# Layer 0's output projections moved from the routing stage into the attention stage, with four query tiles to a loop turn

## The chip, the core and the metric

The kernel runs on one core of a Trainium2 chip, as one program launched once. A core has five engines that run side by side, each through its own instruction list in order: TensorE (PE in the profile; PEld is its weight load), VectorE (DVE), ScalarE (ACT), GpSimd (POOL) and SyncE (SP), which here only issues DMAs. They wait for each other on semaphores. The metric is the time of one execution on the device in microseconds (us), lower is better.

## What is computed

Two transformer layers on x of shape 4 x 1024 x 256, all in float32. What matters here is layer 0:

```python
xn = layernorm(x)
# sparse attention, 16 heads of 16: only the 16 largest scores of a row are kept, the rest count as 0
q, k, v = heads(xn @ Wq + bq), heads(xn @ Wk + bk), heads(xn @ Wv + bv)
s = softmax(keep_top_16(q @ k.T / sqrt(16)))
attn = concat(s @ v) @ Wo + bo
# dense attention, 4 query heads of 64 on one compressed key/value head, on rmsnorm(xn)
X = xn + concat(softmax(q2 @ Kc.T / 8) @ Vc) @ Wo2.T
nx = rmsnorm(X) * g2
# router: 8 experts, the best two of each row; shared expert on every row
ffn = X + shared(nx) + sum_of_two_experts(nx)
x = x + attn + ffn
```

Layer 1 has the same outline (an attention, eight experts, the best two of each row) and is not touched.

## The kernel before, in words

The program is a row of stages with a barrier of all engines between them: `project0` (name prefix `pj_`, layernorm and the projections of layer 0), `attend` (`at_`), `route0` (`rt_`), the experts of layer 0 (`moe`, `e_`), `project1` (`p_`), the experts of layer 1, `attend1` (`a_`). The change touches `attend` and `route0`.

`attend` works on 32 tiles of 128 query rows (8 in each of the 4 batches). A tile has 20 units: in each of 4 groups four sparse heads and one dense head, so every fifth unit is dense. A unit is a 128 x 1024 matrix of scores and passes these steps: PE multiplies (`scores`, lines 643 and 645), ACT copies the scores out (`copy`, 718), DVE finds the eight largest (775), the negative of the row's maximum (798), replaces them (799) and finds the next eight (807); DVE masks 288 of the columns (786) and POOL the other 736 (847, 850); ACT takes the exponential with its row sum (`exp`, 729); PE transposes (`turn`, 655), ACT copies the transposed weights (`copy_turned`, 740), PE multiplies with the values (`outputs`, 678). A dense unit skips the search: DVE takes one maximum (794).

The order on each engine is written by hand. `long_ticks` (line 100) writes, for every engine alike, a program of steps k = 0, 1, 2, ..., and at step k it puts each function of that engine's list for unit k minus its lag. The lists are

```python
PE    [(0, scores), (6, turn), (9, outputs1), (8, outputs0), (10, turn_back)]
ACT   [(0, copy), (5, exp), (6, copy_turned), (9, outputs_out), (13, store)]
DVE   [(0, first_eight), (1, threshold), (0, without), (1, mask), (10, divide)]
```

so the engines hold to one rhythm, and a name of step k is used below for all of them, counted from a tile's first unit. A loop turn is `U = 2 * TU` = 40 units, two tiles. Per batch the first turn is written out apart and the other three are one loop body that is run three times (`Fori(1, rounds)`, line 118); the outer loop (line 130) runs three times. At the end of a tile (step 28 to 32) come four functions. `outputs_out` (748, 749) copies the two output banks to `at_oT`, still transposed and not divided by the row sums. `turn_back` (698) transposes them back to query rows: six transposes, into `at_pT`, the very PSUM banks that `turn` fills for every unit. `divide` (814, 818, 822) takes the reciprocals of the sums and multiplies by them on the way out of `at_pT`; only then may PE's next `turn` write there. `store` (757) issues two DMAs to `scr_o0` and `scr_o1`. SP loads q2 for each tile and fills a part of `scr_xs` with zeros (610).

`route0` works on 8 blocks of 512 rows. PE transposes the loaded outputs of both attentions (`turn_o`, 1140) and multiplies them by Wo2 (`first`, 1154) and Wo (1175); DVE adds the results to xn (1287) and x (1307, 1308, 1321); then come the rms norm (`nx`, 1300), the router's logits (911), the softmax and the choice of two experts (`Slots.choose`, 946 to 958), the row numbers in the sorted buffer (`Slots.place`, 967 to 976), the shared expert (1164, 1177). POOL splits one expert's weights per block (1364 to 1368), fetches the next ones (1360) and, when DVE has the row numbers (976), scatters the block's rows to `scr_xs` in eight indirect DMAs (1014). Three buffers of `nx` go round: `norm` of block i waits until the scatters of block i-3 have landed.

## Time and profile before

| | us |
|---|---|
| median of 3 runs | 3738.91 (3735.26 to 3739.15) |
| the profiled execution | 3736.99 |
| its span, from the first to the last instruction | 3735.2 |
| DVE busy | 2903.6 (78%) |
| PE busy | 2950.5 (79%) |
| ACT busy | 2403.5 (64%) |
| POOL busy | 2429.0 (65%) |
| mean granted TensorE clock | 0.895 of full speed |

The page of the profile gives busy times over the whole span, a row of digits for each engine in 40 equal slices of 93.4 us, and groups of instructions by line with what ended the idle time before them. The attention stage lies between 161 and 2509 us, the routing stage between 2509 and 2746 us.

### The profile page before, as it was taken

How to read it: one execution, taken by the hardware profiler on the slowest of the kernel's cores; microseconds unless marked ns; L12 is line 12 of the kernel's file. 1: busy time of each engine (PE TensorE's matmuls, PEld its weight loads, DVE VectorE, ACT ScalarE, POOL GpSimd, SP SyncE). 2: the span in 40 equal slices, each digit the busy share in tenths (PEclk: the TensorE clock that was granted, in tenths of full speed). 3: DMA queues.
4: the chain of work that ended last, by engine and by line, in shares of the span. 5: the costliest groups of instructions: out<-in, count | busy, mean ns of one | idle time of the engine just before them, and what ended most of it. 6: DMA issues, size and time to landing. Idle time of an engine off the chain costs nothing. (4 is left out here: it accounts for less than half of the span.)

```text
span 3735.2 us, 79330 instructions
## 1 busy us (share of the span) xinstructions
PE 2950.5 (79%) x22624; PEld 2046.3 (55%) x22625; DVE 2903.6 (78%) x5191; ACT 2403.5 (64%) x4110; POOL 2429.0 (65%) x1422
## 2 busy tenths in 40 slices
PE   8778777787777777777777877777989857699899
PEld 5455544554555455445555545456767644588566
DVE  5599999999999999999999999965633355455444
ACT  3288888888888888888888888863434423122111
POOL 3488888888888888888888888864610056800221
PEclk9888898888989898898888889888999978899999
DMA  6910100410010320001231000114522255522332
GB/s 217 220 33 24 38 22 24 85 46 23 24 38 23 67 66 22 22 25 38 47 70 38 21 22 24 38 42 164 175 79 84 85 203 196 171 67 67 127 118 90
DMA packets 233445, 278.80 MB, mean 75 GB/s; under 512 B 29012, under 2 KB 198740, under 8 KB 232788
## 3 DMA queue, kind: packets, MB, share of 16 engines
q1 hardware_dynamic: 202866, 214.31, 19.8%
q0 software_dynamic: 16384, 48.25, 3.8%
q10 hardware_dynamic: 13794, 11.43, 0.9%
q8 instruction: 186, 3.05, 0.4%
q14 instruction: 215, 1.76, 0.2%
HBM read 136.03 MB, written 137.89 MB: 73 GB/s over the span
## 5 line engine op out<-in xcount | busy, mean ns | idle before, releaser
L847 POOL TENSOR_SCALAR at_w<-at_sb,at_m 128x736 f32<-128x736 f32 x512 | 1113.4, 2175 | 287.8 <-DVE at_m L807 224.8
L655 PE MATMUL at_pT<-ident,at_w 128*128 128x128 f32 x5120 | 816.7, 310 | 460.8 <-ACT at_wT L740 305.8
L655 PEld LDWEIGHTS at_pT<-ident,at_w 128*128 128x128 f32 x5120 | 654.3, 158 | 812.1 <-ACT at_wT L740 484.2
L850 POOL TENSOR_TENSOR at_w<-at_w,at_sb 128x736 f32<-128x736 f32 x512 | 896.7, 1751 | 42.7
L718 ACT ACTIVATE at_sb<-at_pS 128x1024 f32<-128x1024 f32 x640 | 677.3, 1059 | 213.8 <-PE at_pS L645 144.9
L740 ACT ACTIVATE at_wT<-at_pT 128x512 f32<-128x512 f32 x1280 | 718.1, 633 | 124.2 <-PE at_pT L655 124.2
L775 DVE MAX8 at_m<-at_sb 128x8 f32<-128x1024 f32 x512 | 624.7, 1220 | 71.1 <-ACT at_sb L718 57.9
L807 DVE MAX8 at_m<-at_cut 128x8 f32<-128x1024 f32 x512 | 620.3, 1211 | 0.0
L799 DVE MATCH_REPLACE8 at_cut<-at_m,at_sb 128x1024 f32<-128x1024 f32 x512 | 618.8, 1209 | 0.0
L729 ACT ACTIVATE at_w<-at_w,at_negm 128x1024 f32<-128x1024 f32 x512 | 606.3, 1184 | 3.5 <-POOLq L842 2.8
L645 PE MATMUL at_pS<-st_k,st_q 96*128 96x512 bf16 x1024 | 350.2, 428 | 33.0 <-issue 26.9
L678 PE MATMUL at_pO<-at_wT,at_v 128*32 128x128 f32 x8192 | 316.1, 302 | 0.0
L1958 POOL DMA_INDIRECT a_got<-scr_ys,py x64 | 60.8, 950 | 350.2 <-POOLq L59 228.6
L786 DVE SCALAR_TENSOR_TENSOR at_w<-at_sb,at_m 128x288 f32<-128x288 f32 x512 | 276.9, 541 | 0.0
L678 PEld LDWEIGHTS at_pO<-at_wT,at_v 128*32 128x32 f32 x8192 | 236.6, 121 | 57.9 <-issue 52.9
L643 PE MATMUL at_pS<-at_kc,at_q 64*128 64x512 f32 x512 | 255.3, 619 | 12.0 <-DMA at_kc<-scr_kcT 12.0
L1511 PE MATMUL e_pH<-w,e_xT 128*128 x864 | 241.6, 415 | 12.9 <-POOL w L1468 6.1
L1732 POOL DMA_INDIRECT p_got<-scr_ys,py x64 | 61.0, 954 | 275.2 <-POOLq L59 251.8
L1511 PEld LDWEIGHTS e_pH<-w,e_xT 128*128 128x128 f32 x864 | 156.2, 191 | 63.4 <-issue 32.7
L1533 PE MATMUL e_pY<-w,e_hT 128*128 x1296 | 189.6, 291 | 0.5 <-issue 0.3
L1533 PEld LDWEIGHTS e_pY<-w,e_hT 128*128 128x128 f32 x1296 | 163.4, 189 | 2.0 <-issue 1.1
L729 ACT ACTIVATE at_w<-at_sb,at_negm,rs 128x1024 f32<-128x1024 f32 x128 | 161.7, 1263 | 0.0
(264 smaller groups left out, 3800.2 us busy)
## 6 DMA issues: line engine op xcount, KB each, us to landing
scr_xs<-at_zero SPq DMA_DIRECT2D x28, 1408.0 KB, 5.9
e_xb<-scr_xs SPq DMA_DIRECT2D x144, 128.0 KB, 2.0
scr_ys<-e_yb SPq DMA_DIRECT2D x144, 128.0 KB, 1.7
st_q<-scr_qP SPq DMA_DIRECT2D x96, 128.0 KB, 4.8
st_k<-scr_kP SPq DMA_DIRECT2D x96, 128.0 KB, 6.8
scr_o<-at_o ACTq DMA_DIRECT2D x64, 128.0 KB, 1.8
rt_o<-scr_o SPq DMA_DIRECT2D x16, 512.0 KB, 4.7
e_raw<-in_e_w POOLq DMA_DIRECT2D x16, 512.0 KB, 4.8
```

Source lines behind the costliest of these rows:

```text
L655: m = e.transpose(pT[:, j, (c % 4) * P:(c % 4 + 1) * P], w[:, u % R, c * P:(c + 1) * P], ident[:])
L678: m = e.matmul(out, vals, wT[:, slot, c * P:(c + 1) * P], start=(c == 0), stop=(c == QT - 1), skip_group_check=True)
L718: e.activation(sb[:, u % R, :], pS[:, u % 2, :], ACT.Copy).then_inc(copied, 1)
L729: e.activation(w[:, u % R, :], (sb if dense(u) else w)[:, u % R, :], ACT.Exp, bias=negm[:, u % R:u % R + 1], scale=rs2[:, bass.ds(tile(bi, ...
L740: e.activation(wT[:, u % RT, j * BANK:(j + 1) * BANK], pT[:, j, :], ACT.Copy).then_inc(pT_free[j], 1)
L775: e.max(m8[:, z, 0:8], sb[:, z, :]).then_inc(dve, 1)
L799: e.match_replace(cut[:, order(u), :], m8[:, z, 0:8], sb[:, z, :], NEG).then_inc(dve, 1)
L807: e.max(m8[:, z, 8:16], cut[:, order(u), :]).then_inc(thr_ok, 1)
L847: e.tensor_scalar(w[:, z, CUT:], sb[:, z, CUT:], m8[:, z, TOPK - 1:TOPK], None, ALU.is_ge).then_inc(pmask, 1)
L850: e.tensor_tensor(w[:, z, CUT:], w[:, z, CUT:], sb[:, z, CUT:], ALU.mult).then_inc(pmask, 1)
L1511: m = e.matmul(pH[j][:], xT[:, j, px, c, :], w1[:, pw, bass.ds(x, 1), c, :].rearrange("p x f -> p (x f)"), start=(i == 0 and c == 0), stop ...
L1533: m = e.matmul(pY[j][:], hT[:, j, ph, f, :], w2[:, pw, bass.ds(x, 1), f, :].rearrange("p x d -> p (x d)"), start=(f == 0 and i == 0), stop ...
```

## The change

The projections by Wo and Wo2, the biases and the sums with xn and x leave `route0`; `attend` makes them for each tile and stores two rows of results, `x1` = xn + dense part (the X of the reference) and `sum` = X's projection of the sparse heads with the bias, plus x. What it does in detail:

- A loop turn has four tiles (`AT_ONCE = 4`), so 80 units, and a batch two turns. The loop body is run once for each batch.
- The outputs stay transposed, since a product with Wo wants them so. In place of transposing them back, the reciprocals are brought to their layout: `invert` (DVE, lag 7) takes the reciprocals of the 20 sums, `widen` (ACT, lag 8) spreads them to 128 x 768 in `rwide`, `spread_out` (PE, lag 10) multiplies that by the identity into `at_pT` (six plain products), and `divide` (DVE, lag 9, before it was 10) multiplies `oT` by `at_pT`, in place.
- `project` (PE, lags 12, 14 and 15) multiplies in three pieces: identity by xn and Wo2 by the dense part (three products of 128 x 256), identity by x and two of Wo (three), the other two of Wo (two). They go to `pX`, an unused half of an output bank; `take0` and `take1` (ACT, lags 13 and 16) copy it out, `store` (lag 17) stores it, `load_x` (lag 17) loads xn and x of the next tile, two more DMAs.
- `rwide` and the rows to be stored share a buffer, `ends`; the fill of zeros has a narrower source and so pieces of 512 bytes instead of 1 KB.
- ACT waits for POOL's memsets at the start of the stage and issues six DMAs for the weights ahead of its first copy.
- `route0` starts from `x1` and `sum`. `turn_o`, `first`, the wo products of `out`, `add_first` and the addition of bo are gone; the order of the rest is new, as the last two loops of the diff show (PE's, then DVE's).

```diff
-ROUNDS = QT // 2
+AT_ONCE = 4
+ROUNDS = QT // AT_ONCE
...
-            def turn_back(bi, r, u, phase):
+            def spread_out(bi, r, u, phase):
+                if u % TU != TU - 1:
+                    return
+                t, before = tile(bi, r, u), pT_uses(bi, r, u, phase)
+                e.wait_ge(widened, t + 1)
+                for j in range(2):
+                    e.wait_ge(pT_free[j], before + 1)
+                    for g in range((GROUPS, 2)[j]):
+                        m = e.matmul(pT[:, j, g * P:(g + 1) * P], rwide[:, GROUPS * j + g, :], ident[:],
+                                     start=True, stop=True)
+                m.then_inc(spread, 1)
+
+            def project(bi, r, u, phase, part):
...
+                if part == 0:
+                    e.wait_ge(o_ok, t + 1)
+                    e.wait_ge(xt_in, 32 * (t + 1))
+                if part < 2:
+                    e.wait_ge(taken, 2 * t + part + 1)
+                    e.matmul(pX, ident[:], xt[:, part, :], start=True, stop=False, skip_group_check=True)
+                if part == 0:
+                    for c in range(CH):
+                        m = e.matmul(pX, oT[1][:, c * P:(c + 1) * P], wo2[:, c, :], start=False, stop=(c == CH - 1),
+                                     skip_group_check=True)
+                    m.then_inc(proj, 1)
+                for g in ((), (0, 1), (2, 3))[part]:
+                    m = e.matmul(pX, oT[0][:, g * P:(g + 1) * P], wide[:, g, :], start=False, stop=(g == GROUPS - 1),
+                                 skip_group_check=True)
...
-            long_ticks(e, BATCH, ROUNDS, U, [(0, scores), (6, turn), (9, outputs1), (8, outputs0), (10, turn_back)])
+            long_ticks(e, BATCH, ROUNDS, U, [(0, scores), (6, turn), (9, outputs1), (8, outputs0), (10, spread_out),
+                                              (12, project0), (14, project1), (15, project2)])
...
+            e.wait_ge(pad, 1)
+            for j in range(GROUP):
+                src = I["wo"].rearrange("(g j d) n -> j d g n", g=GROUPS, j=GROUP)[j]
+                e.dma_start(wide[WIDE * j:WIDE * j + HD0], src).then_inc(wo_in, 16)
+            e.dma_start(wo2[:], chunked(I["wo2"])).then_inc(wo_in, 16)
+            e.dma_start(wide[P - HD0:P - HD0 + 1, GROUPS - 1, :], I["bo"].unsqueeze(0)).then_inc(wo_in, 16)
...
+            def widen(bi, r, u, phase):
+                if u % TU != TU - 1:
+                    return
+                t = tile(bi, r, u)
+                e.wait_ge(inverted, t + 1 + 2)
+                e.wait_ge(spread, t + 1)
+                e.wait_ge(stored, 32 * (t + 1))
+                rb = rsum[:, u // TU % 2, :].rearrange("p (b u) -> p b u", u=BLKU)
+                e.activation(rwide[:, 0:GROUPS, :].rearrange("p b (j d) -> p b j d", j=GROUP),
+                             rb[:, :, 0:GROUP].unsqueeze(3).to_broadcast([P, GROUPS, GROUP, WIDE]), ACT.Copy)
+                e.activation(rwide[:, GROUPS:, :].rearrange("p g (j d) -> p (g j) d", j=2),
+                             rb[:, :, GROUP].unsqueeze(2).to_broadcast([P, HEADS1, HD1]), ACT.Copy).then_inc(widened, 1)
...
+            long_ticks(e, BATCH, ROUNDS, U, [(0, copy), (5, exp), (6, copy_turned), (8, widen), (9, outputs_out), (13, take0), (16, take1), (17, store),
+                                              (17, load_x)])
...
+            def invert(bi, r, u, phase):
+                if u % TU != TU - 1:
+                    return
+                e.wait_ge(exped, unit(bi, r, u) + 1 + R)
+                e.reciprocal(rsum[:, u // TU % 2, :], sums[:, u // TU % 2, :]).then_inc(inverted, 1)
+
             def divide(bi, r, u, phase):
...
+                t = tile(bi, r, u)
+                e.wait_ge(oT_ok, t + 1 + 1)
+                e.wait_ge(spread, t + 1 + 1)
+                for j, n in enumerate((BANK, 2 * P)):
+                    e.tensor_tensor(oT[j][:], oT[j][:], pT[:, j, 0:n], ALU.mult).then_inc(pT_free[j], 1)
...
-            long_ticks(e, BATCH, ROUNDS, U, [(0, first_eight), (1, threshold), (0, without), (1, mask), (10, divide)])
+            long_ticks(e, BATCH, ROUNDS, U, [(0, first_eight), (1, threshold), (0, without), (1, mask), (7, invert), (9, divide)])
...
             for i in range(BLOCKS):
...
+                turn(i)
+                if i:
+                    slots.rank(e, i - 1)
+                    if i == 1:
+                        e.wait_ge(shared_in, 32)
+                    hidden(i - 1, 0)
+                e.wait_ge(evac, CH * (i + 1))
                 slots.logits(e, i, nxT[:, i % 2], wr)
...
                 if i:
                     hidden(i - 1, 1)
                     out(i - 1)
...
             for i in range(BLOCKS):
+                if i:
+                    slots.place(e, step, i - 1)
+                    multiply(i - 1, 0)
                 slots.shift(e, step, i)
                 if i + 1 < BLOCKS:
+                    norm(i + 1)
                 if i:
                     multiply(i - 1, 1)
+                slots.choose(e, step, i)
                 if i + 1 < BLOCKS:
                     sum_up(i + 1)
+                if i + 2 < BLOCKS:
+                    variance(i + 2)
                 if i:
                     add_out(i - 1)
```

How it moves instructions, at the two places that the prediction speaks of. First VectorE at the end of a tile, inside the loop body of `attend`: the end of step 29 and the start of step 30. Before:

```order
L794 TENSOR_REDUCE at_m<-at_sb 128x1
L779 ISA
L786 SCALAR_TENSOR_TENSOR at_w<-at_sb,at_m 128x288
L813 REGISTER_ALU
L814 RECIPROCAL at_rsum<-at_sums 128x20
L815 ISA
L818 TENSOR_TENSOR at_o<-at_pT,at_rsum 128x256
L822 TENSOR_TENSOR at_o<-at_pT,at_rsum 128x256
L827 ISA
L773 REGISTER_ALU
L775 MAX at_m<-at_sb 128x8
```

Now the same engine at the end of step 28 and the start of step 29 (line 893 is 807 of before, 880 is 794, 872 is 786):

```order
L882 ISA
L884 TENSOR_SCALAR at_negm<-at_m 128x1
L885 MATCH_REPLACE at_cut<-at_m,at_sb 128x1024
L865 ISA
L872 SCALAR_TENSOR_TENSOR at_w<-at_sb,at_m 128x288
L905 REGISTER_ALU
L908 TENSOR_TENSOR at_oT<-at_oT,at_pT 128x512
L908 TENSOR_TENSOR at_oT<-at_oT,at_pT 128x256
L910 ISA
L891 REGISTER_ALU
L893 MAX at_m<-at_cut 128x8
L878 REGISTER_ALU
```

The two multiplications stand one step sooner, the first is twice as wide, and the reciprocal is gone from there: it stands two steps up in this list, behind the mask of step 26.

Then ScalarE from step 27 into step 28, in the same loop body. Before:

```order
L740 ACTIVATE at_wT<-at_pT 128x512 x2
L746 REGISTER_ALU
L748 ACTIVATE at_oT<-at_pO 128x512
L749 ACTIVATE at_oT<-at_pO 128x256
L714 REGISTER_ALU
L716 ISA
L718 ACTIVATE at_sb<-at_pS 128x1024
```

These are the end of step 28 and the start of step 29. Now, from the end of step 27 to the end of step 28:

```order
L793 ACTIVATE at_wT<-at_pT 128x512 x2
L808 REGISTER_ALU
L810 REGISTER_ALU
L812 ACTIVATE at_ends<-at_rsum 128x512
L814 ACTIVATE at_ends<-at_rsum 128x256
L767 REGISTER_ALU
L769 ISA
L771 ACTIVATE at_sb<-at_pS 128x1024
L776 REGISTER_ALU
L782 ACTIVATE at_w,at_sums<-at_w,at_negm 128x1024
L792 REGISTER_ALU
L793 ACTIVATE at_wT<-at_pT 128x512 x2
L799 REGISTER_ALU
L801 ACTIVATE at_oT<-at_pO 128x512
```

`widen` (812, 814) stands ahead of the copy of step 28, and with it everything that ACT does from there on stands behind DVE's reciprocal. `outputs_out` (801) follows behind the copy of the transposed weights, as before.

## Rows read from the trace of the kernel before

**Rows 1.** The page's second part, VectorE: busy tenths in 40 slices of 93.4 us.
```profile
DVE  5599999999999999999999999965633355455444
```
**Rows 2.** Waits of VectorE, 300 to 2400 us: us in total, times, longest.
```profile
DVE at_m L775 <- ACT at_sb L718: 45.9, 38, 4.0
```
**Rows 3.** VectorE's timeline at a tile's end: start, duration, [idle before <-releaser].
```profile
989.11 1.22 DVE L775 MAX8 at_m<-at_sb 128x8 f32<-128x1024 f32 x1
...
996.98 1.22 DVE L807 MAX8 at_m<-at_cut 128x8 f32<-128x1024 f32 x1
...
999.78 0.27 DVE L814 RECIPROCAL at_rsum<-at_sums 128x20 f32<-128x20 f32 x1
1000.15 0.42 DVE L818 TENSOR_TENSOR at_o<-at_pT,at_rsum 128x256 f32<-128x256 f32 x1
...
1001.23 1.23 DVE L775 MAX8 at_m<-at_sb 128x8 f32<-128x1024 f32 x1 [0.32 <-DVE at_o L822]
...
1004.80 1.23 DVE L775 MAX8 at_m<-at_sb 128x8 f32<-128x1024 f32 x1 [0.72 <-ACT at_sb L718]
```
**Rows 4.** ScalarE's timeline over the same tile's end.
```profile
988.06 1.14 ACT L729 ACTIVATE at_w<-at_w,at_negm 128x1024 f32<-128x1024 f32 x1
...
989.19 1.07 ACT L740 ACTIVATE at_wT<-at_pT 128x512 f32<-128x512 f32 x2
990.15 0.61 ACT L748 ACTIVATE at_oT<-at_pO 128x512 f32<-128x512 f32 x1
...
990.95 1.02 ACT L718 ACTIVATE at_sb<-at_pS 128x1024 f32<-128x1024 f32 x1
991.87 1.23 ACT L729 ACTIVATE at_w<-at_sb,at_negm,rs 128x1024 f32<-128x1024 f32 x1
```
**Rows 5.** TensorE's timeline behind the tile's end and at the next loop turn's start.
```profile
1000.63 1.97 PE L655 MATMUL at_pT<-ident,at_w 128*128 128x128 f32 x8 [5.54 <-DVE at_o L818]
...
1033.74 0.94 PE L645 MATMUL at_pS<-st_k,st_q 96*128 96x512 bf16 x2 [2.77 <-issue]
```
**Rows 6.** VectorE's timeline: the first and the last start of a repeated turn.
```profile
456.57 1.23 DVE L775 MAX8 at_m<-at_sb 128x8 f32<-128x1024 f32 x1 [3.96 <-ACT at_sb L718]
...
2346.78 1.23 DVE L775 MAX8 at_m<-at_sb 128x8 f32<-128x1024 f32 x1 [2.62 <-ACT at_sb L718]
```
**Rows 7.** SyncE's queue: first load of the routing stage, first load of the experts.
```profile
2509.54 0.40 SPq L1100 DMA_DIRECT2D rt_o<-scr_o  x1
...
2745.90 0.36 SPq L1432 DMA_DIRECT2D e_xb<-scr_xs  x1
```
**Rows 8.** Stretch 2657 to 2681: us, busy PE, PEld, DVE, ACT, POOL, PEclk, DMA, GB/s.
```profile
2657.00:2681.00 24.00, 22.60 (x112) 17.14 (x111) 15.67 (x43) 10.49 (x22) 14.92 (x15) 1.00 0.55 187
```
**Rows 9.** TensorE's timeline in the routing stage: transposes, eight records of a projection.
```profile
2606.92 1.04 PE L1140 MATMUL rt_pT<-ident,rt_nx 128*128 128x128 f32 x8
...
2616.21 1.89 PE L1154 MATMUL rt_pA<-rt_wo,rt_oT 128*128 128x256 f32 x8
```
**Rows 10.** GpSimd's timeline in the routing stage: the first scatter, then one block.
```profile
2557.44 1.16 POOL L1014 DMA_INDIRECT scr_xs<-rt_nx,pos  x1 [31.01 <-DVE pos L976]
...
2605.06 1.24 POOL L1014 DMA_INDIRECT scr_xs<-rt_nx,pos  x1 [6.56 <-DVE pos L976]
...
2616.98 2.35 POOL L1367 TENSOR_TENSOR w<-rt_raw,w 128x1024 fp32r<-128x1024 f32 x1
...
2620.87 1.54 POOL L1360 DMA_DIRECT2D rt_raw<-in_e_w  x2 [0.30 <-POOL w L1368]
2628.96 1.24 POOL L1014 DMA_INDIRECT scr_xs<-rt_nx,pos  x1 [6.55 <-DVE pos L976]
```
**Rows 11.** VectorE's timeline in the routing stage; the last two are one instruction, two blocks.
```profile
2596.00 0.68 DVE L1287 TENSOR_TENSOR rt_xn<-rt_xn,rt_pA 128x512 f32<-128x512 f32 x1
...
2617.09 2.29 DVE L958 TENSOR_TENSOR rt_g_both<-oh 128x32 f32<-128x32 f32 x1
...
2708.90 0.19 DVE L958 TENSOR_TENSOR rt_g_both<-oh 128x32 f32<-128x32 f32 x1
```

More of the change, by code:

```diff
@@ L494, in attend @@
         TU = GROUPS * BLKU
-        U = 2 * TU
+        U = AT_ONCE * TU
         BU = QT * TU
@@ L510, in attend @@
         rsum = s.sb("rsum", [P, 2, TU])
-        oT = s.sb("oT", [P, 2, BANK])
-        o = [s.sb(f"o{j}", [P, 2, DIM]) for j in range(2)]
+        oT = [s.sb(f"oT{j}", [P, n]) for j, n in enumerate((BANK, 2 * P))]
+        wide = s.sb("wide", [P, GROUPS, DIM])
+        wo2 = s.sb("wo2", [P, CH, DIM])
+        xt = s.sb("xt", [P, 2, DIM])
+        ends = s.sb("ends", [P, (GROUPS + 2) * P])
+        rwide, o = ends[:].rearrange("p (g q) -> p g q", q=P), ends[:, 0:2 * DIM]
         pS = s.ps("pS", [P, 2, SEQ])
@@ L528, in attend @@
         oT_ok = s.sem("oT_ok")
-        back = s.sem("back")
-        divided = s.sem("divided")
+        inverted = s.sem("inverted")
+        widened = s.sem("widened")
+        spread = s.sem("spread")
         o_ok = s.sem("o_ok")
-        stored = [s.sem(f"stored{j}") for j in range(2)]
+        proj = s.sem("proj")
+        taken = s.sem("taken")
+        wo_in = s.sem("wo_in")
+        xt_in = s.sem("xt_in")
+        stored = s.sem("stored")
         dve = s.sem("dve")
@@ L624, in _ @@
             e.sem_inc(av, GR)
-            e.sem_inc(back, 1)
+            e.sem_inc(proj, 1)
+            e.sem_inc(spread, 1)
             def scores(bi, r, u, phase):
@@ L692, in turn_back, with project0, project1, project2 @@
                 t = tile(bi, r, u)
-                before = pT_uses(bi, r, u, phase)
-                e.wait_ge(oT_ok, t + 1 + 1)
-                for j in range(2):
-                    e.wait_ge(pT_free[j], before + 1)
-                    for g in range((GROUPS, 2)[j]):
-                        m = e.transpose(pT[:, j, g * P:(g + 1) * P], oT[:, j, g * P:(g + 1) * P], ident[:])
-                m.then_inc(back, 1)
-            long_ticks(e, BATCH, ROUNDS, U, [(0, scores), (6, turn), (9, outputs1), (8, outputs0), (10, turn_back)])
+                if part == 0:
+                    if phase == "first" and u < TU:
+                        e.wait_ge(wo_in, 16 * (GROUP + 2))
+                    e.wait_ge(o_ok, t + 1)
[11 more added lines that the diff above has]
+                                 skip_group_check=True)
+                if part == 2:
+                    m.then_inc(proj, 1)
+            def project0(bi, r, u, phase):
+                project(bi, r, u, phase, 0)
+            def project1(bi, r, u, phase):
+                project(bi, r, u, phase, 1)
+            def project2(bi, r, u, phase):
+                project(bi, r, u, phase, 2)
+            long_ticks(e, BATCH, ROUNDS, U, [(0, scores), (6, turn), (9, outputs1), (8, outputs0), (10, spread_out),
+                                              (12, project0), (14, project1), (15, project2)])
         @b.scalar
@@ L754, in store @@
                 t = tile(bi, r, u)
-                e.wait_ge(o_ok, t + 1 + 2)
-                for j in range(2):
-                    e.dma_start(scr[f"o{j}"].rearrange("(t p) d -> p t d", p=P)[:, bass.ds(t, 1), :],
-                                o[j][:, u // TU].unsqueeze(1)).then_inc(stored[u // TU], 16)
-            long_ticks(e, BATCH, ROUNDS, U, [(0, copy), (5, exp), (6, copy_turned), (9, outputs_out), (13, store)])
-            for j in range(2):
-                e.wait_ge(stored[j], 32 * (BATCH * ROUNDS + 1))
+                e.wait_ge(taken, 2 * t + 2 + 1)
+                for j, name in enumerate(("x1", "sum")):
+                    e.dma_start(tiled(scr[name], t, 1), o[:, j * DIM:(j + 1) * DIM].unsqueeze(1)).then_inc(stored, 16)
+            long_ticks(e, BATCH, ROUNDS, U, [(0, copy), (5, exp), (6, copy_turned), (8, widen), (9, outputs_out), (13, take0), (16, take1), (17, store),
+                                              (17, load_x)])
+            e.wait_ge(stored, 32 * (TILES + 1))
         @b.vector
@@ L1049, in route0 @@
         ms, vs, sd, rs = (s.sb(n, [P, BT]) for n in ("ms", "vs", "sd", "rs"))
-        oT = [s.sb(f"oT{j}", [P, CH, BLK]) for j in range(2)]
         nxT = s.sb("nxT", [P, 2, CH, BLK])
@@ L1212, in _ @@
         def _(e):
-            for j in (1, 0):
-                e.dma_start(wo[j][:], chunked(I[("wo", "wo2")[j]])).then_inc(wo_in[j], 16)
             for dst, src in consts:
                 e.dma_start(dst, src).then_inc(loaded, 16)
-            def take(name, i, dst):
-                for c in range(CH):
-                    e.wait_ge(turned, CH * use[name, i] + c + 1)
-                    e.activation(dst[:, c, :], pT[:, c, :], ACT.Copy).then_inc(evac, 1)
+            for dst, src in zip((ws1, ws2), expert_weights(I, 0, 0, FF0)):
+                e.dma_start(dst[:], src).then_inc(shared_in, 16)
             def take_nx(i):
```

243 lines of the change are left out of this document (80 added, 163 removed).

## The prediction, as put on record before the changed kernel was timed

> **What bounds the kernel now.** I read the page's busy slices first: VectorE stands at nine tenths or more from the third slice to the 26th, the whole attention stage [rows 1]. Its waits say how little is left there: 45.9 us of 2100 go to scores that ScalarE has not yet copied, in 38 places [rows 2]. So in `attend` time is what VectorE does and the few waits that end at its search. They lie in two kinds of place. At a tile's end, from the reciprocal at 999.78 to the next search at 1001.23, 1.45 us pass without a search, and 0.72 us more are waited one step later: 2.17 us a tile [rows 3]. And where a loop body starts again VectorE waits 2.1 to 4.0 us [rows 6] (first and last of the eight starts of the inner loop), since every engine jumps there and scores come late; TensorE shows 2.77 us put down to issue at such a place [rows 5]. The other engines have room: TensorE waits 5.54 us at each tile's end for the division [rows 5].
>
> The routing stage lasts from 2509.54 to 2745.90, 236.4 us [rows 7]. One block takes 23.9 us (scatters from 2605.06 to 2628.96) [rows 10]. TensorE is busy 22.60 of 24 us there at full clock, VectorE 15.67, GpSimd waits 6.55 for VectorE's row numbers [rows 8, 10]: TensorE bounds it.
>
> **The change, part by part.** Base: the profiled execution, 3736.99 us, 1.9 below the median of 3738.91. The result is read against the median, so 1.9 is added at the end.
>
> *Loop starts.* With four tiles a turn a batch has two turns, the first written out and the other a body run once. The eight inner starts go; the two of the outer loop stay. Eight stalls between 2.12 and 3.96 us with a mean of 2.75, read like the two in rows 6, make **-22 us**. That a body run once pays nothing at its end is assumed here (a rival below). Bounds: 0 and -24.
>
> *The tile's end on VectorE.* Removed: the 2.17 us above, with the reciprocal, two multiplications and the late copy. Added: a reciprocal two steps sooner, 0.27; two multiplications of 512 and 256 columns. From the old 1.45 I take off the 0.37 from the reciprocal to the first multiplication and add 0.68 - 0.42 = 0.26 for the wider one (a 512-column product with one operand in PSUM takes 0.68) [rows 11]: 1.34. Together 1.6 us, if the operands are there. Are they? The new chain runs through all engines. The reciprocal stands where VectorE's search starts at 989.11, and ends at 989.4. ScalarE's `widen` waits for it: 0.9 us (estimate: as `outputs_out` from 990.15 to 990.95, 0.80, and a little for the broadcast), to 990.35. Behind it on ScalarE stand one after the other, by starts in rows 4: copy 0.92 (990.95 to 991.87), sparse exp 1.13 (988.06 to 989.19), two copies of turned weights 0.96 (to 990.15), `outputs_out` 0.80, copy 0.92, dense exp 1.23. That is 5.96: at 996.3 the turned copies of the next unit start, and the first, about 0.6, frees the bank for `spread_out`. TensorE's six products of 128 columns follow. A product of 256 columns costs 1.89 / 4, about 0.44, by starts 0.43 (eight records are four products) [rows 9], so one of 128 columns 0.215 and six 1.3 at full clock, 2.6 at half. The divide can thus start at 998.4 or 999.7 with 0.2 for two semaphores. VectorE, whose work from 989.11 to 996.98 is unchanged and 0.2 longer by the reciprocal, arrives at 997.2 [rows 3]. It waits **1.2 us at full clock, 2.5 at half**.
>
> Which clock? After 5.54 us idle eight transposes take 1.97 us, where such eight take 1.04 at full clock [rows 5, 9]; so a gap of that size costs the clock. Before the spread TensorE will have idled about 2 and then nearly 3 us around one turn of eight transposes, while ScalarE is held by `widen`. The shorter gap of 2.77 in rows 5 is followed by scores at 0.94 us the pair, which I read as half clock too. I take half. The Trainium skill, "TensorE: Matmul & The Clock Gate", Part 4 (PE-mode transpose), says that transposes do not count as busy time toward the clock; by it the turn just before the spread would not lift the clock and the tile's end would cost the larger figure, while if transposes count like products it would cost the smaller one; rows 5 fit the first but cannot tell.
>
> So a tile's end becomes 1.6 + 2.5 = 4.1 against 2.17: +1.9 us, times 31 tiles **+59 us** (+0.6 and +20 at full clock). Bounds: below, no wait at all, -0.6 x 31 = -18, if ScalarE catches up; above, 4 us a tile where the chain slips a step.
>
> *`project`, the takes, stores and loads.* TensorE gets eight products of 128x256, 3.4 us a tile at 0.43 each, and loses six transposes, 0.9. ScalarE gets two copies and two more DMA issues (0.40 each where SyncE issues) [rows 7]. All lie beside VectorE's searches, covered by TensorE's 5.54 us and by ScalarE's lead: **0**, the cover's loss is the third rival. Stage start: a wait for wider memsets and six issues at 0.40 stand ahead of the first copy, **+2 us** (0 to 5). Stage end: behind the last division come 3.4 us of products and a copy before the store, **+4 us** (2 to 7).
>
> *The routing stage.* TensorE loses per block the transposes of the outputs, 2 x 1.04, `first`, 2 x 1.89, and eight products by Wo, 3.4 [rows 9]: 22.60 - 9.3 = 13.3 us left. VectorE loses two sums of 0.68 and one with the bias: about 13. GpSimd loses nothing: from its first scatter, 2605.06, to the end of the splits, 2620.87, 15.81, and 1.53 for the next fetches [rows 10] is 17.34 us. So **GpSimd becomes the bound**, 17.34 us a block against 23.9. The first row numbers came at 2557.44, 47.9 us into the stage, since block 0's outputs had to be turned and multiplied first; now I expect them at about 26.6 (loads, norm, turn, logits, choice, rank). The end: 26.6 + 7 x 17.34 + 10.2 for the last scatters + 4 for landing and barrier = 162; with a little contention 163 against 236.4, **-73 us**. Bounds: if one block takes 16 us by overlap -82; if TensorE's and VectorE's chain binds at 20, -54.
>
> Sum: 3737.0 - 22 + 59 + 2 + 4 - 73 = 3707, and with 1.9 **3709 us**.
>
> **Rivals.**
> *The spread at full clock.* For it: idle time before the spread is shorter than the 5.54 us after which rows 5 show half clock. Against: there is nothing but transposes and short scores in between. -22 + 20 + 2 + 4 - 73: **3670 us**.
>
> *The routing stage is bound by VectorE and TensorE, not GpSimd.* VectorE's small instructions on 32 columns take 2.29 us while GpSimd splits weights and 0.19 when it does not [rows 11]; GpSimd's own subtraction lasts 2.35 [rows 10]. So they are held for GpSimd's instruction, and in the new order the held ones may fall on the chain from logits to row numbers, with TensorE's clock falling in the gaps. 20 us a block, +19: **3728 us**. The Trainium skill, "SBUF — State Buffer", says that GpSimd and a VectorE instruction with two SBUF inputs share a port pair as an exclusive lock; by it each block pays up to a whole GpSimd instruction for each such VectorE instruction, where my sum takes none of it on the chain; rows 10 and 11 agree (2.29 beside 2.35).
>
> *Slower than before: TensorE and ScalarE become the bound of the attention.* They answer each other in a ring (turn, copy, outputs). Into it come `widen` 0.9, two takes 0.7, two issues 0.8, the spread 2.6 and the projections 6.9, all at half clock, less 1 for the transposes: 10.9 us a tile. What it replaces is the wait of 5.54 us; 5.4 are left, and if 1.7 of it overlaps, 3.7 fall on VectorE: +115 in place of +59 and more idle at half clock besides: **3765 us**. It decides from 3.1 us a tile on: -22 + 2 + 4 - 73 = -89, and 96 / 31 = 3.1 make it slower by 7 us. Against it: ScalarE copies at 990.95 what VectorE searches behind 996.98, a lead of over 5 us [rows 3, 4].
>
> *The change doesn't do what it says: a body run once still pays the stall at its entry and exit.* Then -22 falls away, **3731 us**. Against: what costs is the jump back, and none is left inside a batch.
>
> **How the numbers follow.** Forecast 0.60 (3685 to 3725, from 15.7 to 19 us a block and a wait of 2 to 3 us a tile), full clock 0.16, routing bound elsewhere 0.09, slower 0.08, no gain from the loop 0.05, 0.02 for none of these. The range takes in all but the slower one and the tails: 3660 to 3733. A measurement of this kernel tells some 0.2%, 7.5 us, from no change. Faster by more, below 3731.4: 0.60 + 0.16 + 0.08 + half of the fourth, 0.86; within 0.06; slower 0.08.
>
> **What would show it.** In the new profile: no long waits of VectorE inside a batch at the place of the old turn starts; at each tile's end a wait of about 2.5 us of VectorE for `at_pT` written by the spread, and the spread's six products taking 2.6 us (1.3 shows the first rival); ScalarE waiting about 2 us for the reciprocal before `widen`. In the routing stage: GpSimd without a wait for row numbers and scatters 17.3 us apart; waits of 2 to 3 us there with VectorE or TensorE in between show the second rival. Waits of VectorE for scores, spread over all steps of a tile rather than at its end, show the third. Wrong would be the whole if `attend` lasts over 2430 us or the routing stage over 200.

## The result, and the profile after

| | before | changed |
|---|---|---|
| median, us | 3739.03 (3735.26 to 3744.96) | 3720.57 (3720.32 to 3726.97) |
| profiled execution, us | 3736.99 | 3726.97 |
| its span, us | 3735.2 | 3724.8 |

The changed kernel takes 0.9957 of the time of before (95% interval 0.9947 to 0.9968), some 16 us less by the ratio and 18.5 by the medians. 3709 was forecast, 30 us less than before, so the gain is a little over half of what the sum gave. The range of 3660 to 3733 holds it, and it is faster by over 0.2%, as the largest chance had it.

The profiled execution, the longest of the five, gained 10.0 us: `attend` became 49.8 us longer, `route0` 60.8 us shorter. (In a second profile of the same kernel, below, they are 44.3 longer and 58.7 shorter, so such differences hold to some us.) SyncE's first load of the routing stage and the first of the experts, after, in the same view as [rows 7]:

```profile
2559.35 0.98 SPq L1160 DMA_DIRECT2D rt_x<-scr_x  x2
...
2734.89 0.36 SPq L1427 DMA_DIRECT2D e_xb<-scr_xs  x1
```

The routing stage lasts 175.5 us where it lasted 236.4 [rows 7].

**The attention.** The waits of VectorE from 300 to 2400 us, after, where [rows 2] had 45.9 us for scores:

```profile
DVE at_oT L908 <- PE at_pT L710: 76.6, 28, 2.8
DVE at_m L893 <- DVE at_oT L908: 8.9, 28, 0.3
DVE at_m L861 <- issue: 6.9, 2, 3.6
```

The waits for scores are gone but for two, at the outer loop's starts; at each tile's end 2.7 us are waited for the spread (line 710). The chain that leads there, after: VectorE's timeline with the wait, then ScalarE's and TensorE's (start, duration, [idle before <- releaser]), as in [rows 3 to 5]:

```profile
1009.82 0.51 DVE L872 SCALAR_TENSOR_TENSOR at_w<-at_sb,at_m 128x288 f32<-128x288 f32 x1
1013.05 1.02 DVE L908 TENSOR_TENSOR at_oT<-at_oT,at_pT 128x512 f32<-128x512 f32 x2 [2.73 <-PE at_pT L710]
1014.40 1.23 DVE L893 MAX8 at_m<-at_cut 128x8 f32<-128x1024 f32 x1 [0.33 <-DVE at_oT L908]
```

```profile
1002.63 0.63 ACT L812 ACTIVATE at_ends<-at_rsum 128x512 f32<-128x512 f32 x1 [3.02 <-DVE at_rsum L899]
1003.16 0.40 ACT L814 ACTIVATE at_ends<-at_rsum 128x256 f32<-128x256 f32 x1
1003.47 1.00 ACT L771 ACTIVATE at_sb<-at_pS 128x1024 f32<-128x1024 f32 x1
...
1009.33 1.12 ACT L793 ACTIVATE at_wT<-at_pT 128x512 f32<-128x512 f32 x2
```

```profile
1006.14 1.14 PE L668 MATMUL at_pT<-ident,at_w 128*128 128x128 f32 x8 [2.46 <-ACT at_wT L793]
1010.01 2.93 PE L710 MATMUL at_pT<-ident,at_ends 128*128 128x128 f32 x12 [2.73 <-ACT at_wT L793]
```

ScalarE stands idle 3.02 us for the reciprocal. The five steps behind `widen` run from 1003.47 to 1009.33, 5.86 us (5.96 in the prediction), and the spread takes 2.93 us. TensorE's granted clock over these stretches (start:end, length, busy PE, PEld, DVE, ACT, POOL with their counts, PEclk, DMA, GB/s):

```profile
1006.10:1007.30 1.20, 1.14 (x8) 0.84 (x8) 1.20 (x2) 1.20 (x4) 1.12 (x2) 1.00 0.02 7
1007.20:1007.40 0.20, 0.08 (x1) 0.00 (x0) 0.20 (x1) 0.20 (x2) 0.20 (x1) 1.00 0.00 0
1007.40:1007.60 0.20, 0.00 (x0) 0.00 (x0) 0.20 (x2) 0.20 (x1) 0.20 (x1) 0.51 0.00 0
1010.00:1012.90 2.90, 2.89 (x13) 2.82 (x14) 0.32 (x1) 0.45 (x1) 2.73 (x2) 0.50 0.00 0
```

The transposes before the last gap still had the full clock (2.4 GHz). It fell at the very start of the gap, 0.1 us after the last transpose, and the whole spread ran at the lower level (1.2 GHz).

**The routing stage.** GpSimd's timeline, after: the first scatter, then the first of blocks 3 and 4, and the last of all; as in [rows 10]:

```profile
2591.43 1.07 POOL L1098 DMA_INDIRECT scr_xs<-rt_nx,pos  x1 [14.00 <-DVE pos L1060]
...
2646.76 1.04 POOL L1098 DMA_INDIRECT scr_xs<-rt_nx,pos  x1 [0.30 <-issue]
...
2664.29 1.04 POOL L1098 DMA_INDIRECT scr_xs<-rt_nx,pos  x1 [0.30 <-issue]
...
2723.70 0.97 POOL L1098 DMA_INDIRECT scr_xs<-rt_nx,pos  x1 [0.30 <-issue]
```

The blocks are 17.5 us apart and GpSimd waits for nobody from block 2 on: the 6.55 us for row numbers are gone. VectorE's instruction that took 2.29 us beside a split [rows 11] now takes 0.19 in these blocks, since it falls beside the scatters:

```profile
2665.90 0.19 DVE L1042 TENSOR_TENSOR rt_g_both<-oh 128x32 f32<-128x32 f32 x1
```

### The profile page after: what moved, and what is told of

The parts are those of the page before. It is cut to its first block and busy times, and to the rows that moved or that the text cites. A ratio compares the mean times of both kernels' runs of the same rounds, so it can differ in the third digit from the quotient of the medians.

```text
span 3724.8 us, 78258 instructions
## 1 busy us (share of the span) xinstructions
PE 2999.5 (81%) x22944; PEld 2092.2 (56%) x22945; DVE 2878.0 (77%) x5167; ACT 2429.1 (65%) x4211; POOL 2425.3 (65%) x1423
## 5 line engine op out<-in xcount | busy, mean ns | idle before, releaser
L668 PE MATMUL at_pT<-ident,at_w 128*128 128x128 f32 x5120 | 779.3, 300 | 395.0 <-ACT at_wT L793 389.5
L668 PEld LDWEIGHTS at_pT<-ident,at_w 128*128 128x128 f32 x5120 | 621.5, 153 | 740.8 <-ACT at_wT L793 457.2
L793 ACT ACTIVATE at_wT<-at_pT 128x512 f32<-128x512 f32 x1280 | 709.8, 626 | 1.5 <-PE at_pT L668 1.4
L658 PE MATMUL at_pS<-st_k,st_q 96*128 96x512 bf16 x1024 | 335.6, 412 | 14.1 <-ACTq L751 5.8
L691 PE MATMUL at_pO<-at_wT,at_v 128*32 128x128 f32 x8192 | 308.3, 297 | 0.3 <-issue 0.3
L1549 ACT ACTIVATE e_xT<-e_pX 128x256 fp32r<-128x256 f32 x144 | 55.5, 385 | 161.8 <-PE e_pX L1492 157.9
```

The costliest lines, as they stand in the source:

```text
L668: m = e.transpose(pT[:, j, (c % 4) * P:(c % 4 + 1) * P], w[:, u % R, c * P:(c + 1) * P], ident[:])
L691: m = e.matmul(out, vals, wT[:, slot, c * P:(c + 1) * P], start=(c == 0), stop=(c == QT - 1), skip_group_check=True)
L793: e.activation(wT[:, u % RT, j * BANK:(j + 1) * BANK], pT[:, j, :], ACT.Copy).then_inc(pT_free[j], 1)
```

## The experiments

All times are medians. The changed kernel ran once more, beside three of the kernels below, with

> The changed kernel itself once more, beside the three above, as their reference on the same chip: 3720 to 3727 us, a tile's period of 73.65 us.

Measured: 3723.4 us (3720.64 to 3724.63), 0.9963 (0.9949 to 0.9977) of before; the tile's period 73.6 us again. Where two distances from the changed kernel are given below, they are from 3720.6 and from this 3723.4.

**What a loop start costs.**

```diff
-AT_ONCE = 4
+AT_ONCE = 2
```

> The changed kernel with two tiles to a loop turn instead of four, everything else as changed. Theory (the jump back at an inner loop's start costs VectorE 2 to 4 us each time): eight such starts come back, about 22 us, 3742 us against 3720.6; the trace shows eight long waits of VectorE for scores that the four-tile form hasn't. Rival (the starts cost nothing once the tile's end waits for the spread anyway, since both waits are put down to late scores): within 5 us of 3720.6.

Measured: 3751.6 us, 1.0035 of before (1.002 to 1.0049), 27 to 29 us over the changed kernel by the ratios, 25 us by the profiled spans (3749.5 against 3724.8). Its waits of VectorE, 300 to 2400 us:

```profile
DVE at_oT L908 <- PE at_pT L710: 76.3, 28, 2.8
DVE at_m L861 <- issue: 28.8, 9, 3.5
```

28.8 us in nine places (the tenth, 3.28 us, lies behind 2400) against 6.9 in two: 25 us for the eight inner starts, about 3.2 each, where they had 2.75 in the kernel before. The wait at the tile's end is untouched. With four tiles the starts are really gone. The same edit made on the kernel with the earlier reciprocal (below):

> The changed kernel with invert at lag 6 and two tiles to a turn instead of four. Theory (the two edits are independent): eight starts of the inner loop come back at about 3.5 us each as in the same pair without the moved reciprocal (28.8 us of such waits in ten places against 6.9 in two), 3642 + 22 to 28 = 3664 to 3670 us. Rival (without the wait at the tile's end the cost of a start falls or grows, as ScalarE and TensorE have another lead): under +12 or over +35 us.

Measured: 3662.5 us, 0.98 of before (0.9785 to 0.9815), against 3641.9 with four tiles: +20.6 us, just under the 22 to 28 that were expected and far from the rival. The eight inner starts cost 1.9 to 3.9 us there, 2.7 in the mean. So the two edits add to within some 5 us.

**What the tile's end costs: the spread.** First its price, each product made twice:

```diff
-                    for g in range((GROUPS, 2)[j]):
+                    for g in list(range((GROUPS, 2)[j])) * 2:
```

> The changed kernel with each of the spread's six products made twice. Theory (the spread is on VectorE's path at half clock): its 2.93 us come in full a second time at each of 31 tiles, +2.7 x 31 = +84 us: 3805 us, VectorE's wait 5.4 us. At full clock it would be +1.3 x 31 = +40: 3761 us. Rival (what VectorE waits for is not the spread but something beside it): under +10 us.

Measured: 3781.9 us, 1.0111 (1.0093 to 1.0129), 58 to 61 us over the changed kernel's two medians, between the two figures. TensorE's row tells why:

```profile
801.60 4.34 PE L710 MATMUL at_pT<-ident,at_ends 128*128 128x128 f32 x24 [2.72 <-ACT at_wT L793]
```

24 records take 4.34 us where 12 took 2.93: the second half of them needed 1.4 us, the full clock's price (the granted clock is 0.50 from 802.0 to 804.5 and 1.00 from 805.0 on). This tile is one of the cheapest; others take up to 5.49 us. In all, VectorE's waits at the division from 300 to 2400 us grew from 76.6 to 125.5 us in 28 places, 1.75 each, which at 31 or 32 tiles is 54 to 56 of the 58 to 61 us. So the spread is on VectorE's path with all that it takes, and the clock came back within it. Then the clock itself: three products nobody reads fill TensorE's gap ahead of the spread.

```diff
+            def warm(bi, r, u, phase):
...
+                e.wait_ge(oT_ok, tile(bi, r, u) + 1 + 1)
+                e.wait_ge(taken, 2 * tile(bi, r, u) + 1)
+                for _ in range(3):
+                    e.matmul(pX, ident[:], wide[:, 0, :], start=True, stop=True, skip_group_check=True)
...
-            long_ticks(e, BATCH, ROUNDS, U, [(0, scores), (6, turn), (9, outputs1), (8, outputs0), (10, spread_out),
+            long_ticks(e, BATCH, ROUNDS, U, [(0, scores), (6, turn), (9, outputs1), (8, outputs0), (10, warm), (10, spread_out),
```

> The changed kernel with three products of 128x256 that nobody reads put on TensorE ahead of the spread, in its idle time, as soon as the output banks are copied out; the output is unchanged. Theory (the spread is slow because TensorE idled before it, and is on the path): the spread's twelve records take 1.3 to 1.6 us instead of 2.93, VectorE's wait falls from 2.7 to about 1.3 us, 31 x 1.4 = 43 us less: 3677 us. Rival (the clock doesn't come back so soon, or the three products push the spread later): the spread still takes 2.9 us, 0 to +20 us: 3720 to 3740 us.

Measured: 3696.5 us, 0.9885 (0.9868 to 0.9901), 24 to 27 us less than the changed kernel. TensorE's timeline, and the granted clock:

```profile
560.68 2.72 PE L722 MATMUL at_pO<-at_wide,ident 128*128 128x256 f32 x6
563.24 1.52 PE L710 MATMUL at_pT<-ident,at_ends 128*128 128x128 f32 x12
```

```profile
560.00:562.00 2.00, 2.00 (x8) 1.66 (x7) 2.00 (x5) 2.00 (x4) 1.92 (x2) 0.50 0.00 0
562.00:564.00 2.00, 2.00 (x11) 1.52 (x10) 1.48 (x2) 1.59 (x4) 2.00 (x2) 0.71 0.02 4
```

The spread takes 1.52 us and VectorE waits 1.4 us instead of 2.7 at most tiles (49.7 us in 29 places). At every third or fourth tile the spread takes 2.1 to 2.4 us and the wait is still 2.4 to 2.7, so some 25 us came instead of 43. That the low clock is half of the spread's price is shown: work without any use makes the kernel faster.

**Moving the chain instead.** The spread one step sooner:

```diff
-            long_ticks(e, BATCH, ROUNDS, U, [(0, scores), (6, turn), (9, outputs1), (8, outputs0), (10, spread_out),
+            long_ticks(e, BATCH, ROUNDS, U, [(0, scores), (6, turn), (9, outputs1), (8, outputs0), (9, spread_out),
-            n = (bi * ROUNDS + r) * (U + AT_ONCE) + k + max(k - 4, 0) // TU
-            return n if phase == "first" or k > 3 else n - 1
+            n = (bi * ROUNDS + r) * (U + AT_ONCE) + k + max(k - 3, 0) // TU
+            return n if phase == "first" or k > 2 else n - 1
...
-            return n + (U if phase == "drain" else k // TU * TU + TU + 4)
+            return n + (U if phase == "drain" else k // TU * TU + TU + 3)
```

> The changed kernel with spread_out at lag 9 instead of 10, so one step sooner on TensorE, ahead of the turn of the next unit; the bank counts are adapted. Theory (VectorE's wait of 2.7 us at each tile's end is the chain of the step between): the spread can start one copy, one exponential and one pair of turned copies sooner, the wait goes, 28 to 31 times 2.7 = 76 to 84 us less: 3637 to 3645 us, with VectorE's waits at the division under 0.3 us. Rival (the next turn, now held for the division, makes the scores of the following step late, as 0.72 us in the kernel before): part of it comes back, 1 to 2.7 us a tile: 3670 to 3720 us.

Measured: 3743.4 us (3731.97 to 3752.3), 1.0009 (0.9998 to 1.0021), slower than the changed kernel: the rival, and beyond its upper end. VectorE's wait at the division is gone, as the theory had it, and others stand in its place (the profile is that of the fastest of ten executions, 3731.97 us, so it shows less than the median has):

```profile
DVE at_m L861 <- ACT at_sb L771: 64.5, 68, 2.7
DVE at_m L861 <- issue: 9.6, 2, 4.9
```

The timeline of TensorE between two tiles shows from where:

```profile
428.55 1.94 PE L668 MATMUL at_pT<-ident,at_w 128*128 128x128 f32 x8 [1.52 <-ACT at_wT L793]
430.42 1.94 PE L691 MATMUL at_pO<-at_wT,at_v 128*32 128x128 f32 x32
432.29 1.22 PE L725 MATMUL at_pO<-at_xt,ident 128*128 128x256 f32 x2
433.30 1.58 PE L728 MATMUL at_pO<-at_wo,at_oT 128*128 128x256 f32 x4
434.72 0.60 PE L658 MATMUL at_pS<-st_k,st_q 96*128 96x512 bf16 x2
```

```profile
436.52 1.23 DVE L861 MAX8 at_m<-at_sb 128x8 f32<-128x1024 f32 x1 [2.55 <-ACT at_sb L771]
```

In this kernel the spread (417.74, 2.90 us) stands ahead of the scores at 420.57 and the transposes at 422.67, and ScalarE idles 3.82 us for those scores. From there on ScalarE has little lead over VectorE, which waits 1.08 us for scores at 426.94 and 2.55 at 436.52. From 428 to 434 us the granted clock is 0.50, and transposes, outputs and the first projection at that clock stand ahead of the scores at 434.72 that VectorE wants. How much of the loss is the new order and how much the clock, no run separates. It is the kind of loss that the prediction's third rival names, the ring of TensorE and ScalarE, met in another kernel.

The other way is to start the chain sooner. ScalarE idled 3.02 us for the reciprocal, so only that moves:

```diff
-            long_ticks(e, BATCH, ROUNDS, U, [(0, first_eight), (1, threshold), (0, without), (1, mask), (7, invert), (9, divide)])
+            long_ticks(e, BATCH, ROUNDS, U, [(0, first_eight), (1, threshold), (0, without), (1, mask), (6, invert), (9, divide)])
```

> The changed kernel with invert at lag 6 instead of 7, nothing else: the reciprocal stands one step, 3.9 us, sooner on VectorE. In the changed kernel ScalarE waits 3.02 us for it ahead of widen, and all of the chain up to the spread stands behind. Theory (the tile's end is the chain reciprocal, widen, five ScalarE instructions, spread): ScalarE's wait goes, the chain is 3 us sooner, VectorE's wait of 2.73 us at the division falls under 0.3 us, the tile's period from 73.65 to 71 us: 31 x 2.6 = 80 us less, 3640 us. Rival (as with the spread at lag 9, where VectorE's wait went and its waits for scores took its place, since projections at half clock hold the scores back): half or more comes back, 3680 to 3720 us.

Measured: **3641.9 us** (3639.22 to 3650.92), 0.9752 of before (0.9731 to 0.9772), 81 us less than the changed kernel. Its timelines of VectorE and of TensorE at a tile's end:

```profile
628.36 0.51 DVE L872 SCALAR_TENSOR_TENSOR at_w<-at_sb,at_m 128x288 f32<-128x288 f32 x1
628.79 1.01 DVE L908 TENSOR_TENSOR at_oT<-at_oT,at_pT 128x512 f32<-128x512 f32 x2
630.12 1.23 DVE L893 MAX8 at_m<-at_cut 128x8 f32<-128x1024 f32 x1 [0.32 <-DVE at_oT L908]
```

```profile
622.50 1.09 PE L668 MATMUL at_pT<-ident,at_w 128*128 128x128 f32 x8
625.81 2.66 PE L710 MATMUL at_pT<-ident,at_ends 128*128 128x128 f32 x12 [2.21 <-ACT at_wT L793]
```

The spread still runs mostly at the lower clock, but ends at 628.5, just ahead of VectorE, which doesn't wait. (From 300 to 2400 us it waits for the spread at two tiles only, 3.9 us together.) A tile takes 70.85 us instead of 73.65. Nothing came late behind it, unlike in the kernel before, where 0.72 us were waited after the boundary [rows 3]. With the three unread products on top:

> As before with the reciprocal at lag 6, and in addition the three unread products of 128x256 ahead of the spread. Theory (with the reciprocal sooner the spread ends before VectorE comes even at half clock): the products bring nothing more, 0 to -5 us, unless they keep the clock up for the projections behind. Rival (the ring of TensorE and ScalarE is now the bound): full clock is worth something again, -20 us or more against the same kernel without them.

Measured: 3649.0 us, 0.9766 (0.975 to 0.9782): nothing gained, as expected once the spread is off VectorE's path. It is 7 us more than without them, where 0 to 5 less was expected, though the single runs overlap. Nine tiles wait for the spread again, 8.8 us together against 3.9, so the products seem to hold it up a little.

**Are the projections covered?** Each product by Wo and Wo2 twice:

```diff
-                    for c in range(CH):
+                    for c in (0, 0, 1, 1):
...
-                for g in ((), (0, 1), (2, 3))[part]:
+                for g in ((), (0, 0, 1, 1), (2, 2, 3, 3))[part]:
```

> The changed kernel with each product by Wo and Wo2 made twice, six more of 128x256 a tile, 2.6 us at full clock (the stored rows are then doubled projections, so the output is another). Theory (they are covered by TensorE's waits): 0 to +10 us, 3721 to 3733 us, VectorE still waits 2.7 us at the division. Rival (the ring of TensorE and ScalarE is as long as VectorE's tile already): 31 x 2.6 = +80 us, 3800 us.

Measured: 3731.3 us, 0.9982 (0.9973 to 0.9992), 8 to 11 us over the changed kernel, of 80 if they lay on the path. They are covered, but not with much to spare: the two outer starts now cost 5 us each instead of 3.5,

```profile
DVE at_m L861 <- issue: 10.0, 2, 5.0
```

and single tiles 74.4 to 74.9 us.

**The routing stage.** GpSimd's two copies of an expert's weights made twice:

```diff
-                e.wait_ge(w_hi, x + 1)
+                e.wait_ge(w_hi, 2 * x + 1)
+                e.tensor_copy(w1[:, HI, x], raw1[:])
+                e.tensor_copy(w2[:, HI, x], raw2[:]).then_inc(w_hi, 1)
+                e.wait_ge(w_hi, 2 * x + 2)
```

> The changed kernel with GpSimd's two copies of each expert's weights (1.66 us a block together) made twice, in the routing stage alone. Theory (GpSimd bounds the stage): the distance of the scatters grows from 17.5 to 19.3 us, 7 x 1.8 = +12 us and a little at the first block: 3734 us. Rival (the chain of TensorE and VectorE, put down at 16 to 20 us a block, is as long): under +5 us.

Measured: 3737.1 us, 1.0000 (0.999 to 1.0009), 14 to 16 us more. The scatters stand 19.2 us apart,

```profile
2648.40 1.04 POOL L1098 DMA_INDIRECT scr_xs<-rt_nx,pos  x1 [0.30 <-issue]
...
2667.65 1.05 POOL L1098 DMA_INDIRECT scr_xs<-rt_nx,pos  x1 [0.30 <-issue]
```

and the stage lasts 189.8 us, 14 more. What GpSimd gets, the stage pays: GpSimd is its bound. Then the stage's end. In the changed kernel it looks like a chain of VectorE and TensorE:

```profile
2714.65 0.69 DVE L1314 TENSOR_TENSOR rt_hT<-rt_sg,rt_pH 128x512 f32<-128x512 f32 x1
...
2725.91 1.22 DVE L1320 TENSOR_TENSOR rt_x<-rt_x,rt_pB 128x1024 f32<-128x1024 f32 x1 [5.95 <-PE rt_pB L1212]
```

The table of the sorted rows stands ahead of 2714.65 and takes 11.6 us there (from 2703.04), the last part of it beside GpSimd's splits. Moved behind:

```diff
-            slots.table(e, step, G["py0"])
             multiply(BLOCKS - 1, 0)
             multiply(BLOCKS - 1, 1)
             add_out(BLOCKS - 1)
+            slots.table(e, step, G["py0"])
```

> The changed kernel with one thing moved: at the end of the routing stage VectorE builds the table of the sorted rows behind the last block's two multiplications and its sum instead of ahead of them. In the changed kernel the table takes 11.6 us (7.4 before), TensorE waits 9.67 us for the multiplication behind it and then runs at half clock. Theory (the stage's end is this chain, table, multiplication, products at half clock, sum, store): last sum 10 us sooner, the end then set by the last scatters, 5 to 7 us less: 3714 us. Rival (the scatters or the landing set the end anyway): within 1 us of the changed kernel.

Measured: 3720.5 us, 0.9958 (0.9942 to 0.9975), 2.9 us less than the changed kernel beside it and the same as its first 3720.6, within what the runs vary; 3714 was expected. The stage's end in it, SyncE's last store, GpSimd's last scatter and the first load of the experts:

```profile
2712.41 0.36 SPq L1169 DMA_DIRECT2D scr_acc<-rt_x  x1
...
2720.24 0.97 POOL L1098 DMA_INDIRECT scr_xs<-rt_nx,pos  x1 [0.30 <-issue]
...
2731.42 3.83 SPq L1427 DMA_DIRECT2D e_xb<-scr_xs  x4
```

The stage began at 2555.85 here. The last store is issued 156.6 us into it, 11 us sooner than in the changed kernel (167.8), and the stage still ends where it did, at 175.6: 10.2 us after the end of the last scatter. The scatters set the end, as the rival had it. With GpSimd's copies doubled, too, the next stage begins 10.5 us after the last scatter's end.

**A version out of these.** The earlier reciprocal, the table last, and the six loads of Wo, Wo2 and bo on SyncE's queue instead of ahead of ScalarE's first copy, where the wait for the memsets goes too (the diff here shows only their new place):

```diff
             start(0, EARLY)
+            for j in range(GROUP):
+                src = I["wo"].rearrange("(g j d) n -> j d g n", g=GROUPS, j=GROUP)[j]
+                e.dma_start(wide[WIDE * j:WIDE * j + HD0], src).then_inc(wo_in, 16)
...
```

> The changed kernel with three edits: invert at lag 6; the table at the end of the routing stage behind the last sum; the six loads of Wo, Wo2 and bo issued by SyncE behind its first loads instead of by ScalarE ahead of its first copy. The first alone made 3641.9 us. Theory: the loads give back the 4.4 us by which the dense keys' first search came later at the stage's start (187.50 against 183.12), the table 2 to 3 us as measured: 3635 us. Rival (the stage's start waits for SyncE's loads of keys, which now stand behind six more issues): no gain from it, 3640 us.

Measured: 3642.6 us (3636.09 to 3648.43), 0.9749 (0.9734 to 0.9765). The search of the first dense unit stands at 182.77 again, as before the change:

```profile
182.77 1.22 DVE L879 TENSOR_REDUCE at_m<-at_sb 128x1 f32<-128x1024 f32 x1 [2.68 <-ACT at_sb L770]
```

That gives back what the stage's start had lost, 4.4 us in the first profile of the changed kernel and 3.4 in the second (186.54). Its profiled span is 5.3 us below that of the kernel with the earlier reciprocal alone (3635.8 against 3641.1), but the medians don't differ (3642.6 and 3641.9), and 3635 was expected, so a gain from these two edits is not shown. Either version is some 2.5% faster than the kernel before and 2.1% faster than the changed one.

## Why the prediction was right in sign and half wrong in size

| term | forecast, us | measured in the traces, us |
|---|---|---|
| loop starts | -22 | -21 |
| tile's end, 31 times 1.98 (mean period 73.69 against 71.71) | +59 | +61 |
| stage start | +2 | +4.4 |
| stage end | +4 | +5 |
| routing stage | -73 | -60.8 |

*Loop starts.* Right: the eight waits are gone (22 us), the two outer ones cost 6.9 us instead of 6.2.

*Tile's end.* Right, in mechanism and size, although its parts were each an estimate. VectorE's reciprocals of before and its divisions of after, each one tile apart:

```profile
343.82 0.27 DVE L814 RECIPROCAL at_rsum<-at_sums 128x20 f32<-128x20 f32 x1
...
415.51 0.27 DVE L814 RECIPROCAL at_rsum<-at_sums 128x20 f32<-128x20 f32 x1
```

71.69 us before; after, the divisions at 865.47 and 939.10 stand 73.63 apart, +1.94 against the +1.9 of the sum. The wait is 2.7 us (2.5 forecast), since the spread took 2.93 us, 0.3 more than its products were priced. ScalarE waits 3.02 us for the reciprocal, not about 2, which costs nothing, as the chain is counted from the reciprocal on. The choice of the lower clock, on which 39 us hung, was right, but its ground, that a gap of the size of 5.54 us costs the clock, read too much into rows 5. In the kernel before, TensorE stops at 995.1 and the clock is down by 996.5, long before that gap was 5.54 us old. In the changed kernel it is down 0.1 us behind the transposes. With the three unread products it falls while the transposes run (0.87 from 559 to 560, 0.50 from 560 on), after 1.45 us of idle time. So it wasn't the last gap alone that decided. The Trainium skill, "TensorE: Matmul & The Clock Gate", Part 4 (PE-mode transpose), which the prediction weighed, says that transposes do not count as busy time toward the clock; these falls do not speak against it, but no run here separates it from the idle time ahead of the transposes, and the transposes themselves ran at 1.00.

*Stage start and end.* Start: 187.50 against 183.12 for VectorE's search of the first dense unit, +4.4 us. With the six loads on SyncE's queue it stood at 182.77, so it is what stands ahead of ScalarE's first copy that costs them, the six issues and the wait for the memsets together. The two rows, before and after:

```profile
183.12 1.22 DVE L794 TENSOR_REDUCE at_m<-at_sb 128x1 f32<-128x1024 f32 x1 [3.22 <-ACT at_sb L718]
```

```profile
187.50 1.22 DVE L880 TENSOR_REDUCE at_m<-at_sb 128x1 f32<-128x1024 f32 x1 [4.58 <-ACT at_sb L771]
```

End: from the last division at 2550.07 to the next stage 9.3 us, against 4.1 from the one at 2505.42: +5.

*The projections at nothing.* Right as far as the runs tell: no wait for scores stands in the trace, and doubled they cost 8 to 11 us.

*The routing stage.* This is the step that failed, **"The end: 26.6 + 7 x 17.34 + 10.2 for the last scatters + 4 for landing and barrier = 162"**. The bound was right: GpSimd, 17.5 us a block against 17.34, and the doubled copies confirm it. Off were the two ends. The first row numbers came 32.1 us into the stage (2591.43 - 2559.35) and not 26.6, a figure for which no row stood. Most of the difference is one wait that the list of steps behind the 26.6 didn't single out. ScalarE has the square root of the first norm ready at 2569.3, and VectorE goes on 4.2 us later, when a load of constants has landed:

```profile
2573.43 0.18 DVE L1295 RECIPROCAL rt_rs<-rt_sd 128x4 f32<-128x4 f32 x1 [5.48 <-DMA rt_g_tri<-in_tri]
```

A wait of 5.99 us for a load stood at the same instruction in the trace of before (2532.41). From the last scatter's end to the next stage pass 10.2 us, not 4: the only end that the trace of before showed was set by a store, and the scatters' own landing was hidden in it. The seven blocks took 123.3 us, 1.9 more than the sum: the first of them 20.1 us, with 1.9 of waiting for row numbers in it, the last, which fetches no weights, 15.5. Together 5.5 + 6.2 + 1.9 = 13.6, the difference between 175.5 and 162. The rival of this stage didn't come: from block 2 on neither held instructions of VectorE nor TensorE's clock were on its path.

The measured terms of `attend` add to +49 us, against 49.8 seen. For the profiled execution the sum was 3707 us and the trace's is 3727: 12 of the 20 us are the routing stage, 4 the two ends of `attend`, 3 the tile's end and the starts. That the median missed by less, 11.6 us (3720.6 against 3709), is the changed kernel's own spread: its runs lie from 3720.3 to 3727, and the profiled one is the longest.

What the prediction overlooked is more important than what it missed: it worked out that VectorE would wait 2.5 us because the reciprocal stands where it does, and didn't ask what one step sooner would do.

## What to carry to other kernels

When a step is moved so that an engine reaches it sooner, move what it depends on as far, the small first instruction above all: here a reciprocal of 0.27 us, one step too late, cost 2.7 us at every tile and more than all the change gained. Follow such a chain engine by engine with the start times of the trace; the sum came out within 0.2 us a tile. Where a stage gets a new bound, its first result and its last landing need prices of their own, since the trace of before hides both behind the old bound.

## What was not expected of the hardware

- Three products without a reader, 2.72 us of TensorE's idle time, made the kernel some 25 us faster, since at most tiles the next twelve records took some 1.6 us instead of 2.93.
- Moving one consumer's input sooner (the spread) made the kernel slower, with 64.5 us of new waits for scores, while moving the producer (the reciprocal) sooner made it 81 us faster. The timelines read as if the first took TensorE's time from the ring with ScalarE and the second took a wait out of it; no run separates that further.
- The last indirect scatter took 10.2 us from its end on GpSimd to the release of the next stage; the last plain store took 5.0 us from its issue (2740.93 to 2745.90) in the kernel before.
- VectorE's instructions on 64 columns took 1.82 us beside a split of GpSimd, and 0.23 us without one (in the table at the changed kernel's end, and the same instruction in the kernel with the table last). The Trainium skill, "SBUF — State Buffer", calls the port pair that GpSimd and VectorE share an exclusive lock; the two durations fit it, as the slow one ends at 2713.4 with GpSimd's subtraction (2711.01, 2.33 us):

```profile
2711.60 1.82 DVE L1090 TENSOR_TENSOR rt_g_prod<-rt_g_prod,posf 128x64 f32<-128x64 f32 x1
```

```profile
2719.51 0.23 DVE L1090 TENSOR_TENSOR rt_g_prod<-rt_g_prod,posf 128x64 f32<-128x64 f32 x1
```
